# A graph network in three stages: the middle stage on raw rows with centred weights, the last stage's additions moved into PSUM

## The edit

In the middle stage VectorE now writes the raw sum z into its own buffer (with the weights and bias of layer 0 halved, so that x is added once, and epsilon a quarter), and takes mean and variance with batch-norm instructions. TensorE transposes z as it is, and multiplies by W1 centred beforehand by a 128x128 matrix; the deviation is put in when ScalarE scales the product, with a factor per node that GpSimd makes. GpSimd also subtracts the mean and multiplies, for the stored x. Rings of two become rings of four, lags become shorter, and Sqrt gives way to Ln and Exp. In the last stage TensorE copies the scaled sums into one of eight banks by a product with the identity, adds the bias by a product of three rows in bf16, and adds `(1 - slope) * negative part + x`, made by GpSimd in two instructions; ScalarE and VectorE read the bank, and the normalisation is two VectorE instructions on a whole chunk in place of eight.

The diff, cut to its core (`staged` also takes the number of turns per loop pass, 8 in the last stage):

```diff
-    kept = np.concatenate([ident, shift], 1)
+    same_half = (p[:, None] // D == p[None, :] // D) / D
+    kept = np.concatenate([ident, shift, ident - same_half], 1)
...
+        mv = [cb.take(8 * 2).rearrange("p (n s) -> p n s", s=2) for _ in range(4)]
+        inv = [cb.take(8) for _ in range(4)]
         lnv = [cb.take(8) for _ in range(2)]
+        hdv = [cb.take(8) for _ in range(4)]
+        epsq = cb.take(1)
         epst, omslo = cb.take(1), cb.take(1)
+        ones3 = cb.take(P // 2, 3).bitcast(BF16)
...
+        x1o = [*sq, *xds]
+        hso = [*hst, *[t[:, 0:8 * D] for t in rows3_w]]
...
+        v_p = bank[0:8]
...
-            staged(sp, (8, store_x1, 4), (11, store_h, 2), (0, load_x, 4))
+            staged(sp, (0, load_x, 4), (7, store_x1, 4), (8, store_h, 4))
...
-            def add_x(b, u, i):
-                pool.wait_ge(S["z1"], b + 1)
-                nc.gpsimd.tensor_tensor(nodes(b), nodes(b), xin[u].rearrange("p (n f) -> p n f", f=D), ALU.add).then_inc(S["z"], 1)
-
-            def x1_mul(b, u, i):
-                pool.wait_ge(S["z_rstd"], b + 1)
+            pool.wait_ge(S["dinv_sqrt"], 1)
+            nc.gpsimd.tensor_tensor(dinv[:, :], dinv[:, :], rdin, ALU.mult).then_inc(S["dinv_ready"], 1)
+            pool.wait_ge(S["dinv_ready"], 1)
+
+            def node_scale(b, u, i):
+                pool.wait_ge(S["z_inv"], b + 1)
+                if not first(b, 4):
+                    pool.wait_ge(S["hs_out"], b - 3)
+                held(pool)
+                nc.gpsimd.tensor_tensor(hdv[u], inv[u], at(dinv[:, :], 8 * b, 8), ALU.mult).then_inc(S["z_hd"], 1)
+
+            def make_x1(b, u, i):
                 if not first(b, 4):
                     pool.wait_ge(s_x1st[u], 16 * i)
-                    pool.wait_ge(S["x1_t"], b - 3)
-                nc.gpsimd.tensor_tensor(x1s[u].rearrange("p (n f) -> p n f", f=D), nodes(b), by_node(rstd, b), ALU.mult).then_inc(S["x1m"], 1)
-            staged(pool, (0, add_x, 4), (6, x1_mul, 4))
-
-
-            for u in range(2):
-                pool.wait_ge(s_hsst[u], 16 * uses(u))
+                z = x1s[u].rearrange("p (n f) -> p n f", f=D)
+                y = x1o[u].rearrange("p (n f) -> p n f", f=D)
+                nc.gpsimd.tensor_tensor(y, z, mv[u][:, :, 0].unsqueeze(2).broadcast_to([P, BATCH, D]), ALU.subtract).then_inc(S["zc"], 1)
+                pool.wait_ge(S["zc"], b + 1)
+                nc.gpsimd.tensor_tensor(y, y, inv[u].unsqueeze(2).broadcast_to([P, BATCH, D]), ALU.mult).then_inc(S["x1m"], 1)
+            staged(pool, (2, node_scale, 4), (2, make_x1, 4))
...
-            def add_bias(b, u, i):
-                pool.wait_ge(S["o_sc"], b + 1)
-                nc.gpsimd.tensor_tensor(nodes(b), nodes(b), b1r[:, :].unsqueeze(1).broadcast_to([P, 8, D]), ALU.add).then_inc(S["o_b"], 1)
-
-            def add_x1(b, u, i):
-                pool.wait_ge(S["o_y"], b + 1)
+            def with_x1(b, u, i):
+
+                pool.wait_ge(S["o_neg"], b + 1)
+                pool.wait_ge(s_x1in[u], 16 * (i + 1))
+                if not first(b):
+                    pool.wait_ge(S["o_z"], b - 1)
                 held(pool)
-                nc.gpsimd.tensor_tensor(nodes(b), nodes(b), xdt[u].rearrange("p (n f) -> p n f", f=D), ALU.add).then_inc(S["o_z"], 1)
-
-            staged(pool, (4, add_x1, 2), (1, add_bias, 2))
+                nc.gpsimd.tensor_scalar(xdt[u % 2], xds[u % 2], omslo, None, ALU.mult).then_inc(S["o_t"], 1)
+                pool.wait_ge(S["o_t"], b + 1)
+                nc.gpsimd.tensor_tensor(xdt[u % 2], xdt[u % 2], xin[u], ALU.add).then_inc(S["o_y"], 1)
+            staged(pool, (2, with_x1, 4))
...
-            nc.scalar.preload_act_table_set("sqrt_and_others")
             act.wait_ge(S["deg_max"], 1)
-            nc.scalar.activation(dinv[:, :], dinv[:, :], ACT.Sqrt).then_inc(S["dinv_sqrt"], 1)
-
-            def square(cen, sum2, done):
-                def f(b, u, i):
-                    act.wait_ge(S[cen], b + 1)
-                    if not first(b):
-                        act.wait_ge(S[sum2], b - 1)
-                    held(act)
-                    nc.scalar.activation(sq[u].rearrange("p (n f) -> p n f", f=D), accn[:, bass.ds(8 * b, 8), 0:D], ACT.Square).then_inc(S[done], 1)
-                return f
-
-            def deviation(var_ready, done):
-                def f(b, u, i):
-                    act.wait_ge(S[var_ready], b + 1)
-                    held(act)
-                    nc.scalar.activation(at(rstd, 8 * b, 8), at(var, 8 * b, 8), ACT.Sqrt).then_inc(S[done], 1)
-                return f
+            nc.scalar.activation(dinv[:, :], dinv[:, :], ACT.Ln).then_inc(S["dinv_ln"], 1)
+            act.wait_ge(S["dinv_ln"], 1)
+            nc.scalar.activation(dinv[:, :], dinv[:, :], ACT.Exp, scale=-0.5).then_inc(S["dinv_sqrt"], 1)
+
+            def inverse_z(b, u, i):
+
+                act.wait_ge(S["z_mv"], b + 1)
+                if not first(b, 4):
+                    act.wait_ge(S["x1m"], b - 3)
+                nc.scalar.activation(lnv[u % 2], mv[u][:, :, 1], ACT.Ln, bias=epsq).then_inc(S["z_ln"], 1)
+                act.wait_ge(S["z_ln"], b + 1)
+                nc.scalar.activation(inv[u], lnv[u % 2], ACT.Exp, scale=-0.5).then_inc(S["z_inv"], 1)
 
             def evac2(b, u, i):
                 act.wait_ge(S["x1_t"], b + 1)
@@ -709,15 +722,15 @@
             def scale_h(b, u, i):
 
                 act.wait_ge(S["hsp"], b + 1)
-                if not first(b):
+                act.wait_ge(S["z_hd"], b + 1)
+                if not first(b, 4):
                     act.wait_ge(s_hsst[u], 16 * i)
-                    act.wait_ge(S["hs_acc"], b - 1)
-                held(act)
+                    act.wait_ge(S["hs_acc"], b - 3)
                 for n in range(BATCH):
-                    last = nc.scalar.activation(hst[u][:, n * D:(n + 1) * D], h_p[u][:, n * D:(n + 1) * D], ACT.Copy,
-                                                scale=at(dinv[:, :], BATCH * b + n))
+                    last = nc.scalar.activation(hso[u][:, n * D:(n + 1) * D], h_p[u % 2][:, n * D:(n + 1) * D], ACT.Copy,
+                                                scale=hdv[u][:, n:n + 1])
                 last.then_inc(S["hs_out"], 1)
-            staged(act, (2, square("z_cen", "z_sum2", "z_sq"), 2), (8, evac2, 2), (4, deviation("z_var", "z_std"), 2), (9, scale_h, 2))
+            staged(act, (2, inverse_z, 4), (3, scale_h, 4), (1, evac2, 2))
...
-            nc.scalar.preload_act_table_set("natural_log_exp_and_others")
...
             def negative_part(b, u, i):
 
-                act.wait_ge(S["o_b"], b + 1)
+                act.wait_ge(S["o_v"], b + 1)
                 if not first(b):
                     act.wait_ge(S["o_y"], b - 1)
-                held(act)
-                nc.scalar.activation(xds[u].rearrange("p (n f) -> p n f", f=D), accn[:, bass.ds(8 * b, 8), 0:D], ACT.Relu, scale=-1.0).then_inc(S["o_neg"], 1)
+                nc.scalar.activation(xds[u % 2], v_p[u][:, :], ACT.Relu, scale=-1.0).then_inc(S["o_neg"], 1)
...
+            dve.wait_ge(S["weights_d"], 16 * 7)
+            V.tensor_scalar(w0[:, :], w0[:, :], 0.5, None, ALU.mult)
+            V.tensor_scalar(b0r[:, 0:D], b0r[:, 0:D], 0.5, None, ALU.mult)
...
+            V.tensor_scalar(rdin, accn[:, :, D], 0.0, None, ALU.is_gt)
+            V.memset(epsq, EPS / 4)
             V.tensor_scalar(dinv[:, :], accn[:, :, D], 1.0e-12, None, ALU.max).then_inc(S["deg_max"], 1)
-            V.tensor_scalar(rdin, accn[:, :, D], 0.0, None, ALU.is_gt)
-            dve.wait_ge(S["dinv_sqrt"], 1)
-            link(V.reciprocal(dinv[:, :], dinv[:, :]))
-            link(V.tensor_tensor(dinv[:, :], dinv[:, :], rdin, ALU.mult))
+            dve.wait_ge(S["w1_c"], 1)
+            V.tensor_copy(w1[:, :], bank[4][:, 0:P]).then_inc(S["w1_ready"], 1)
 
             def nodes(b):
                 return accn[:, bass.ds(8 * b, 8), 0:D]
@@ -1023,49 +1037,52 @@
 
             def relu_x(b, u, i):
                 dve.wait_ge(s_xin[u], 16 * (i + 1) + (16 if isinstance(b, int) and b == CHUNKS - 1 else 0))
-                V.scalar_tensor_tensor(nodes(b), nodes(b), 0.0, xin[u].rearrange("p (n f) -> p n f", f=D), ALU.max, ALU.add).then_inc(S["z1"], 1)
-
-            def centre(ready, summed, done):
-
-                def f(b, u, i):
-                    dve.wait_ge(S[ready], b + 1)
-                    V.reduce_sum(at(mean, 8 * b, 8), nodes(b), AX_X).then_inc(S[summed], 1)
-                    dve.wait_ge(S[summed], b + 1)
-                    V.scalar_tensor_tensor(nodes(b), by_node(mean, b), -1.0 / D, nodes(b), ALU.mult, ALU.add).then_inc(S[done], 1)
-                return f
-
-            def variance(ready, summed, done):
-                def f(b, u, i):
-                    dve.wait_ge(S[ready], b + 1)
-                    V.reduce_sum(at(var, 8 * b, 8), sq[u].rearrange("p (n f) -> p n f", f=D), AX_X).then_inc(S[summed], 1)
-                    dve.wait_ge(S[summed], b + 1)
```

(169 more changed lines are left out.)

## The program it belongs to

```python
# N = E = 50000, D = 64; x: (50000, 64), edges (src, dst) sorted by dst
m   = x[src] + edge_attr                                  # layer 0: softmax over each node's edges, per feature
a   = exp(m - segment_max(m, dst)[dst]);  a /= segment_sum(a, dst)[dst]
agg = segment_sum(m * a, dst)
x   = layernorm(x + (relu(agg @ W0.T + b0) + x))          # the middle stage computes this ...

deg  = segment_sum(edge_weight, dst) + 1;  dinv = rsqrt(deg)
h    = x @ W1.T                                           # ... and dinv * h
o    = dinv * (segment_sum(edge_weight * (dinv * h)[src], dst) + dinv * h) + bias    # layer 1
x    = layernorm(x + where(o > 0, o, slope * o))          # the last stage
# layernorm(z) = (z - mean(z)) / sqrt(var(z) + 1e-5) along the 64 features
```

## Baseline

| | value |
|---|---|
| time, median of 3 runs (lowest to highest) | 1833.46 us (1832.84 to 1834.75) |
| the profiled execution: its own time, its span | 1837.09 us, 1835.3 us |
| middle stage, one chunk on VectorE at 850 us | 0.68 (add), 0.67 and 0.67 (two sums), 0.90 (centre), 0.77 (variance), 0.19 (reciprocal), 0.37 us (copy) |
| the same chunk on ScalarE | 0.63 (square), 0.20 (root), 0.58 (evacuate), 1.74 us (8 scalings) |
| the same chunk on GpSimd | 1.18 (add x), 1.04 us (multiply) |
| last stage, one chunk on ScalarE at 1692 us | 0.30 and 0.21 (inverse deviation), 0.63 (negative part), 2.00 us (8 scalings) |
| the same chunk on GpSimd | 1.18 and 1.17 us (two additions) |
| bf16 product of 512 columns (L1201) | 449 ns, mean |

### Its profile

One profiled execution on the slowest core, in us unless ns is written; L12 is line 12 of the kernel. 1 busy time (PEld: TensorE's weight loads), 2 busy tenths in 40 slices (PEclk: granted clock), 3 DMA queues, 4 the chain that ended last, 5 costly groups with the idle time before them and its releaser, 6 DMA issues.

```text
span 1835.3 us, 57953 instructions
## 1 busy us (share of the span) xinstructions
PE 982.5 (54%) x16034; PEld 861.0 (47%) x16034; DVE 1393.5 (76%) x3746; ACT 907.0 (49%) x2770; POOL 1196.0 (65%) x1193
## 2 busy tenths in 40 slices
PE   0546777877777789376751455544444499300000
PEld 0335666766666778265541444444444488300000
DVE  2458999989889899899951454545554599699999
ACT  0277666666666433277772333333333323566663
POOL 0777777777777078555547777777777557744442
PEclk9978888888888999656675666666666699755555
DMA  2135555555455434266643444444444443233332
GB/s 59 37 66 116 123 129 122 126 119 124 117 119 121 107 94 103 85 198 204 201 167 73 103 101 110 100 109 101 109 101 108 100 111 103 79 103 112 105 112 81
DMA packets 278228, 204.61 MB, mean 111 GB/s; under 512 B 94470, under 2 KB 246461, under 8 KB 278142
## 3 DMA queue, kind: packets, MB, share of 16 engines
q1 hardware_dynamic: 238078, 167.44, 32.2%
q0 software_dynamic: 25088, 25.74, 8.3%
q10 hardware_dynamic: 14976, 10.39, 2.2%
HBM read 125.32 MB, written 77.73 MB: 111 GB/s over the span
## 4 chain that ended last, share of the span: by engine, by line
POOL 34%; DVE 22%; issue 21%; ACT 5%; PE 5%; DMA 4%; DVEq 3%; SPq 3%; POOLq 2%; ACTq 0%
POOL work L552 20%; POOL work L511 7%; POOL acc L302 6%; DVE work L1105 4%; DVE work L1090 3%; DMA work<-in_x 2%; DVE work L962 2%; PE bank L1161 2%; DVE work L1095 2%; DVEq L297 1%; DVE onehot L906 1%; DVE acc L1026 1%; ACT acc L640 1%; POOL work L540 1%; DVE work L963 1%
## 5 line engine op out<-in xcount | busy, mean ns | idle before, releaser
L1161 PE MATMUL bank<-steprow,onehot 128*128 128x65 bf16 (+1 forms) x14208 | 585.4, 207 | 315.7 <-DVE onehot L906 287.8
L1161 PEld LDWEIGHTS bank<-steprow,onehot 128*128 128x128 bf16 x14208 | 556.2, 107 | 344.8 <-DVE acc L302 190.6
L511 POOL DMA_INDIRECT work<-in_x,idx_now x392 | 425.0, 1084 | 166.4 <-issue 113.8
L552 POOL DMA_INDIRECT work<-hs_dram,idx_now x392 | 380.4, 970 | 132.8 <-issue 119.1
L906 DVE TENSOR_SCALAR onehot<-node_of,rel 128x512 bf16<-128x512 bf16 x768 | 254.6, 373 | 0.2 <-issue 0.2
L734 ACT ACTIVATE work<-work,ewe 128x64 f32<-128x64 f32 x392 | 98.9, 335 | 308.2 <-DMA work<-hs_dram,idx_now 308.2
L302 POOL TENSOR_TENSOR acc<-acc,work 128x260 f32 (+1 forms) x208 | 168.6, 810 | 118.5 <-ACT work L667 62.0
L934 DVE TENSOR_TENSOR work<-work 128x520 f32<-128x520 f32 x98 | 67.7, 691 | 233.5 <-ACT work L604 233.4
L302 DVE TENSOR_TENSOR acc<-acc,bank 128x260 f32 (+1 forms) x384 | 160.9, 419 | 60.2 <-issue 50.6
L927 DVE TENSOR_SCALAR onehot<-node_of,rel 128x512 bf16<-128x512 bf16 x416 | 200.7, 559 | 1.6 <-PE bank L1161 1.2
L667 ACT ACTIVATE work<-bank 128x260 f32<-128x260 f32 (+1 forms) x208 | 78.3, 385 | 157.2 <-PE bank L1161 126.0
(11 more groups left out here) (183 smaller groups left out, 1792.3 us busy)
## 6 DMA issues: line engine op xcount, KB each, us to landing
steprow<-rows_dram SPq DMA_DIRECT2D x488, 97.5 KB
rows_dram<-work SPq DMA_DIRECT2D x98, 390.0 KB, 3.8
x_dram<-work SPq DMA_DIRECT2D x49, 256.0 KB, 2.0
hs_dram<-work SPq DMA_DIRECT2D x49, 256.0 KB, 2.2
work<-x_dram SPq DMA_DIRECT2D x49, 256.0 KB, 2.7
work<-in_ef SPq DMA_DIRECT2D x97, 128.0 KB
work<-in_x SPq DMA_DIRECT2D x48, 256.0 KB, 2.8
out<-work SPq DMA_DIRECT2D x48, 256.0 KB, 2.2
```

What stands on the lines that cost most here:

```text
L511: nc.gpsimd.indirect_dma_start(g1[u][:, o:o + D], None, x[:, :], bass.IndirectOffsetOnAxis(ap=idx_now[u][:, n:n + 1], axis=0)).then_inc(s_ ...
L552: nc.gpsimd.indirect_dma_start(g3[u][:, n * D:(n + 1) * D], None, hs_d[:, :], bass.IndirectOffsetOnAxis(ap=idx_now[u][:, n:n + 1], axis=0) ...
L1161: last = T.matmul(u[:, q, 0:cols], onehot[:, n, t, q * P:(q + 1) * P], steprow[:, 4 * v + n, t, part, 0:cols], start=(t == 0 and part == 0 ...
```

## Forecast, written ahead of the run

VectorE was taken to bound both node stages before; after, a 3.1 us chunk was put for the middle stage and TensorE as the last stage's bound. 1833 - 42 (middle) - 37 (last) gives 1754 us, range 1728 to 1790.

## Measured

The edit saved 6.3% of the run time.

The changed kernel takes 1718.38 us (median of 4 runs, 1715.03 to 1722.49), beside 1834.11 us of the kernel before: a ratio of 0.937, with a 95% interval of 0.9345 to 0.9394. The profiled execution took 1722.49 us, with a span of 1720.7 us.

What follows compares the result with a forecast made beforehand.

Steps and rivals of the forecast that it cites:

- TensorE as the new bound of the last stage: Last stage: TensorE's 3.9 us a chunk, 4.05 with waits, exceeds VectorE's 3.4 and ScalarE's 3.3; saves 37 us.
- the price of the product: Last stage: each of TensorE's two 512-column f32 products per chunk was put at 1.72 us.
- the same 12 us for the fill: Last stage: the fill, counted with 49 chunks at 4.05 us in about 210 us, in place of 247.
- The prediction's 2.9 us for a product at 0.50: Last stage: f32 products stretched at TensorE's 0.50 clock take 2.9 us each, so a chunk takes 6.3 us.
- The way to a slower kernel: Last stage: f32 products stretch at the 0.50 clock, the stage grows by 72 us, kernel 1863 us; chance of slower 0.05.
- the 79 forecast: Whole kernel: the forecast gain of 79 us, from 42 in the middle stage and 37 in the last.
- the middle stage's period: Middle stage: 3.1 us a chunk, from VectorE's sum of 2.95, where about 3.9 bound it.
- the middle stage's 42 us: Middle stage: 49 chunks at 3.1 us and a shorter drain take about 165 us in place of 207.
- such a shorter end: Middle stage: a shorter drain, counted within the about 165 us without a size of its own.

## Looking back

### Why the prediction was right in direction and wrong in size

The main cause of the measured 115.7 us is that VectorE, which bounded both node stages before and still does, has less to do per chunk: its period fell from 3.9 us (3.7 on average over the stage) to 3.07 us in the middle stage and from 4.85 to 3.36 us in the last one. For the last stage two runs show it. With eight batch-norm aggregates more per chunk on VectorE in the last stage the kernel took 1737.4 us and lost 17.5 us of its gain, and the stage's pace went from 3.37 to 3.68 us a chunk; with one more 512-column f32 product per chunk on TensorE there it took 1724.4 us and lost 4.5, at an unchanged pace of 3.37 us a chunk. For the middle stage it is read from the trace (VectorE is busy 47.6 of 50 us, and waits in its period for no other engine); no run loaded another engine there.

**Wrong: TensorE as the new bound of the last stage.** The prediction put VectorE's new period at 3.4 us, rightly, and then set it aside for TensorE's load of 3.9 us (two f32 products of 1.72 us and a bias product of 0.45), which gave 37 us. The new last stage alone, put into the kernel before, gained 67.8 us (1767.8 us). The mis-sized term is the price of the product: after the first 10 us of the stage it measured 0.86 to 0.96 us from start to start, and a chunk's products 2.2 us. With VectorE's 3.4 us and the same 12 us for the fill, the sum would have been 49 x 3.4 + 12 = 179 us, 68 us saved, and 1723 us in all.

**Where the 1.72 us came from.** It was about the price at the low clock, and the rows beside it in the kernel before said so. The timeline of TensorE there, then the busy times of that stretch (PEclk is the third number from the end):

```profile
414.23 0.52 PE L1201 MATMUL bank<-minus_starts,spread 98*128 98x512 bf16 x1 [3.08 <-DVE work L954]
414.55 1.91 PE L1202 MATMUL bank<-work,nident 128*128 128x512 f32 x2
416.32 0.61 PE L1187 MATMUL bank<-starts,spread 98*128 98x512 bf16 x1
416.72 1.06 PE L1189 MATMUL bank<-kept,work 128*128 128x128 f32 x4
417.57 1.16 PE L1193 MATMUL bank<-kept,work 128*128 128x128 f32 x8
418.56 1.06 PE L1212 MATMUL bank<-w,work 128*128 128x128 f32 x8
```

```profile
414.20:416.50 2.30, 2.27 (x4) 0.76 (x5) 2.25 (x7) 1.10 (x2) 1.69 (x3) 0.53 0.35 81
```

TensorE had been idle for 3.08 us just ahead of these two products, and its clock between 414.5 and 416.4 us was 0.50, the lower level of 1.2 GHz. Three microseconds later the same 512 columns of f32, as four products of 128 (L1193, L1212, two records each), take 1.06 to 1.16 us; between 418.5 and 419.6 us the clock is 1.00. The chain of waits from which the price was read had picked out a slow instance. The prediction's 2.9 us for a product at 0.50 is about what 1.72 us give if they are scaled from the mean clock of the phase, 0.83 between 350 and 460 us; so it seems that this mean stood for the clock of the row. The Trainium skill, in "TensorE: Matmul & The Clock Gate", section "What's actually happening", has the array at 1.2 GHz at rest and at 2.4 GHz when busy; for the two levels the runs agree, with 2.05 us for the product at 0.50 and 1.02 us at 1.00.

**The way to a slower kernel ran the other way.** It assumed that the last stage would keep its clock of 0.50, since it had that before, and that a product would take 2.9 us there. At 0.50 it took 2.05 us, and TensorE did nothing in that stage before. Once it had work, it was busy 8.86 of the first 10 us at 0.50, and then the clock was 1.00 up to 1700 us, at 110 of 148 us busy. A bound on TensorE at the low clock therefore did not last in this stage. Why the clock rose is not shown: in the middle stage of the kernel before TensorE was busy 35.2 of 50 us, at a mean clock of 0.64. A bound by load alone was possible: with two more 512-column f32 products per chunk in the last stage TensorE was busy 50.00 of 50 us at the clock of 1.00, and the kernel took 1751.9 us, a gain of 84.8 us beside the 79 forecast.

**Right: the middle stage's period, by nearly the predicted sum.** 3.1 us was forecast, 3.07 measured; transfers were put at 250 GB/s and a share of 0.8, and are at 256 and 0.77. That it came so close is partly luck, since two errors almost cancel: from start to start VectorE's add takes 0.93 us (838.78 to 839.71) where 0.68 was summed, but the other parts overlap and take 0.13 us less than summed, and the sum had been rounded up from 2.95.

**Slightly too small: the middle stage's 42 us.** The new middle stage alone, with the old last stage, gained 45.2 us in the timed runs (1790.4 us), and the traces show 49.7. The prediction had 165 us in place of 207; the traces have 160.3 in place of 210.0. Of the 7.7 us between 42 and 49.7, 3 come from the old stage, which was put 3 us too short, 2.5 from the new period (3.05 us on average where 3.1 was put) and 2.2 from the start and end of the new stage. Two thirds of the 49.7 us are the period: from the first to the last add VectorE took 178.6 us before and 146.3 after, 32.3 us less. Another 15.9 us lie behind the last add, 27.0 us to the first gather before (931.5 to 958.5) and 11.1 after (897.2 to 908.3). Before, ScalarE had ten chunks left to scale then, at some 2.1 us each; after, three. Its timeline shows the starts of these scalings (of eight, or sixteen for the last two chunks), before and after:

```profile
932.44 1.74 ACT L717 ACTIVATE work<-bank,dinv 128x64 f32<-128x64 f32 x8
936.24 1.74 ACT L717 ACTIVATE work<-bank,dinv 128x64 f32<-128x64 f32 x8
...
949.42 2.10 ACT L717 ACTIVATE work<-bank,dinv 128x64 f32<-128x64 f32 x8
...
951.55 3.86 ACT L717 ACTIVATE work<-bank,dinv 128x64 f32<-128x64 f32 x16
```

```profile
897.77 1.75 ACT L730 ACTIVATE work<-bank,work 128x64 f32<-128x64 f32 x8
...
900.68 3.39 ACT L730 ACTIVATE work<-bank,work 128x64 f32<-128x64 f32 x16
```

The scaling's lag in ScalarE's program went from 9 turns to 3; the prediction counted on such a shorter end without a row for it. That the shorter lag is worth these 16 us is read from the two traces; the old lags were not tried with the new operations.

### What to carry to other kernels

Before an operation is priced from a row, look at what the engine did just ahead of that row and at the granted clock of that moment, not of the phase: here the chain of waits showed an instance that came right after an idle gap, at twice its usual price. TensorE did not keep the clock of its idle stage once it was given work there, so price such work at both levels, and where the price at the higher clock drops below the next engine's load, take that engine as the bound for that case. In a software pipeline over some 50 chunks the lag of the last step is paid once at the end, chunk by chunk; in these traces it was worth about a third of the middle stage's gain.

### What was not expected of the hardware

- GpSimd stretches VectorE where both read SBUF. VectorE's multiplication of two SBUF operands took 0.88 us on average in the changed kernel, where GpSimd's addition was mostly still running at its start, and 0.69 us where GpSimd's pass no longer overlapped; the subtraction that reads PSUM stayed at 0.66 us in all these runs. In the middle stage the add took 0.66 us when GpSimd was idle (at 753.75 us) and 1.01 us in the steady state. The Trainium skill, in "SBUF — State Buffer", section "Who interferes with whom", says that a VectorE instruction with two SBUF inputs contends with a GpSimd instruction that reads SBUF; the runs agree.
- GpSimd's multiplication of a 128x512 tile by one value per partition took 1.62 us on average in the last stage, longer than its addition of two such tiles at 1.27 us.
